# Token mixing by masked scores per batch in place of a convolution of head products, in a fused block on one core

## The chip, the core and the metric

One NeuronCore of a Trainium2 chip runs the whole program. Its engines are PE (TensorE, matmuls into PSUM), DVE (VectorE), ACT (ScalarE), POOL (GpSimd, which reads no PSUM here) and SP (SyncE, which issues the DMAs). Each engine runs its own instructions in order and waits on semaphores. The metric is device microseconds of one launch.

## The reference

Everything is fp32. With x of 16 x 128 x 256 (batch b, channel, position l), 128 channels are 16 groups h of 8 heads i. LN is a layer norm over the 256 positions without weights.

```python
def _L0_xattn_ref(v, k, bias, x1, x2, num_heads):
    vr = v.reshape(B, H, num_heads, L)
    x1r = x1.reshape(B, H, num_heads, L)
    x2r = x2.reshape(B, H, num_heads, L)
    kv = vr[:, :, :, None, :] * x2r[:, :, None, :, :]
    k_f = jnp.fft.rfft(k.astype(jnp.float32), n=fft_size)
    y = jnp.fft.irfft(jnp.fft.rfft(kv, n=fft_size) * k_f[None, :, None, None, :], n=fft_size)[..., :L]
    skip = bias.astype(jnp.float32).reshape(H, num_heads)[None, :, :, None, None]
    y = y + kv * skip
    out = jnp.einsum('bhijl,bhil->bhjl', y, x1r)
...
    g = jnp.einsum('th,ih->ti', xf, gate_w) * gate_s
    u = jnp.einsum('th,ih->ti', xf, up_w) * up_s
    hdn = jax.nn.silu(g) * u
    out = jnp.einsum('ti,hi->th', hdn, down_w) * down_s
...
x = x + jnp.tanh(g_xattn[0]) * _L0_xattn_ref(_layernorm(x, axis=-1), L0_xattn_k, fside_S2_0, ctx_2048, ctx_2048, 8)
x = x + jnp.tanh(g_ffn[0]) * _L0_ffn_ref(_layernorm(x, axis=-1), ...)
```

So per batch and group, with v = LN(x), c = ctx and T the 256 x 256 causal Toeplitz matrix of the group's filter: out[j, l] = sum over i of c[i, l] * sum over m of T[m, l] v[i, m] c[j, m], plus a skip term. There are 64 products of heads (i, j). The feed-forward part (FFN) has 704 inner units and works on pairs of tiles.

## The kernel before

A tile is one group h: 128 partitions hold (batch, head), 256 positions lie along the free axis. Sixteen tiles run through a software pipeline. `run(i, k)` on each engine does step k: token mixing of tile k, preparation of tile k+1 and k+2, and half of the FFN of the pair before (even steps: units 0 to 3, odd steps: units 4 and 5 and the down product). Steps -2 to 5 and the last four are written out, those between run in a hardware loop of four steps.

Token mixing of a tile: `turn_v` transposes v; POOL's `products` (L307) makes `kv`, 1024 columns for (i, batch, j), in each of two blocks of 128 positions; ACT and DVE split it into `kv_hi` and `kv_lo`, and T likewise, since a matmul in fp32r keeps only part of the mantissa; PE's `convolve` multiplies by T (three matmuls a product: high times high, high times low, low times high) into the PSUM tensor `conv`; DVE's `times_c` multiplies by c into `z`; `halve` adds two halves of z on DVE or POOL; PE's `sum_heads` (L791) turns z back and sums the heads into `out_ps`. `sum_skip` (L850) is one matmul in plain fp32. `residual1` gives `x1`; statistics on DVE, `inverse_std` on POOL and `center2`, `normalize2` on ACT give its layer norm `xn`, which `turn_x` transposes; `xT_high` and `xT_low` split it for the FFN. `unit` is gate and up for 128 inner units (12 matmuls of 256 columns, 6 for the last), then `silu` on ACT, `times_up` on DVE, `h_high` on ACT, `h_low` on POOL, and `down` (36 matmuls of 256 columns a pair).

All PSUM is in use: `conv` four banks, `unit_ps` two, `turn_ps` and `out_ps` one each.

## Time and profile before

| what | value |
|---|---|
| median of 3 runs | 243.27 us (243.23 to 244.94) |
| span of the profiled execution | 241.0 us |
| PE busy | 211.7 us (88%) |
| DVE busy | 201.9 us (84%) |
| POOL busy | 200.3 us (83%) |
| ACT busy | 129.7 us (54%) |
| DMA moved | 13.02 MB, mean 54 GB/s |

The span runs from the first to the last instruction of one execution. Busy times of PE overlap (a matmul's row includes its way through the array), so distances between starts tell PE's pace. A group's row gives the count, the busy time in all, the mean of one, and what ended the idle time ahead of it.

### The profile page before, as it was taken

What the parts mean: (1) busy time and instruction counts of PE and PEld (TensorE: products, weight loads), DVE (VectorE), ACT (ScalarE), POOL (GpSimd) and SP (SyncE); (2) the same over time, 40 slices, a digit from 0 to 9 for tenths busy, and PEclk for the clock granted to TensorE, in tenths of its full rate; (3) what the DMA queues carried; (4) which work ended last, traced back from release to release, by engine and by line L of the source; (5) the groups of instructions that cost most, each with busy time, mean ns of one, the idle gap of its engine ahead of it and who ended that gap; (6) DMA issues with size and microseconds to landing.
All of it is one profiled execution on the core that took longest, in us unless ns stands there. A gap on an engine that the chain in (4) does not pass through costs nothing.

```text
span 241.0 us, 4434 instructions
## 1 busy us (share of the span) xinstructions
PE 211.7 (88%) x1372; PEld 187.8 (78%) x1372; DVE 201.9 (84%) x375; ACT 129.7 (54%) x259; POOL 200.3 (83%) x170
## 2 busy tenths in 40 slices
PE   1679867996998998899988998899898998899895
PEld 1657745995978887799878887898788887799795
DVE  4699997997798989978998899989998898887332
ACT  3445753855565763477365754476365654262361
POOL 4988999799999998899899997999899996781050
PEclk9999998999999999999999999999999999999999
DMA  5940202020030203020120203020210001000101
GB/s 183 381 168 0 87 0 91 1 90 0 6 126 3 87 1 131 3 89 0 52 82 15 76 0 131 0 87 0 87 44 0 0 0 46 1 1 3 44 0 44
DMA packets 5936, 13.02 MB, mean 54 GB/s; under 512 B 736, under 2 KB 3744, under 8 KB 5792
## 3 DMA queue, kind: packets, MB, share of 16 engines
q1 hardware_dynamic: 5920, 12.82, 15.3%
q8 instruction: 8, 0.13, 0.2%
q14 instruction: 8, 0.07, 0.1%
HBM read 10.72 MB, written 2.10 MB: 53 GB/s over the span
## 4 chain that ended last, share of the span: by engine, by line
POOL 52%; issue 21%; PE 12%; DVE 7%; ACT 5%; DMA 1%; POOLq 1%; ACTq 0%
POOL kv L315 17%; POOL h_lo L346 8%; POOL xs L340 7%; POOL rstd L304 7%; POOL T_lo L323 5%; POOL vbc L332 5%; DVE kv_lo L610 2%; PE unit_ps L757 2%; PE unit_ps L759 2%; PE unit_ps L758 2%; ACT kv_hi L461 1%; DVE v L592 1%; DVE z L619 1%; DVE wd L685 1%; DMA ins<-packed 1%
## 5 line engine op out<-in xcount | busy, mean ns | idle before, releaser
L315 POOL TENSOR_TENSOR kv<-vT,ins 128x1024 f32<-128x1024 f32 x32 | 76.1, 2377 | 0.4 <-ACT vT L454 0.4
L610 DVE TENSOR_TENSOR kv_lo<-kv,kv_hi 128x1024 fp32r<-128x1024 f32 x32 | 55.1, 1723 | 1.1
L757 PE MATMUL unit_ps<-xT_hi,wgu_hi 128*128 128x256 f32 x176 | 52.3, 297 | 0.9 <-DVE xT_lo L654 0.9
L346 POOL TENSOR_TENSOR h_lo<-h,h_hi 128x256 fp32r<-128x256 f32 x40 | 37.9, 950 | 14.5 <-ACT h_hi L491 14.5
L759 PE MATMUL unit_ps<-xT_hi,wgu_lo 128*128 128x256 f32 x176 | 49.4, 281 | 0.0
L758 PE MATMUL unit_ps<-xT_lo,wgu_hi 128*128 128x256 f32 x176 | 49.3, 280 | 0.0
L619 DVE TENSOR_TENSOR z<-conv,ins 128x1024 f32<-128x1024 f32 x32 | 38.9, 1216 | 3.8 <-PE conv L759 3.8
L757 PE MATMUL conv<-kv_hi,T_hi 128*128 128x512 f32 x96 | 40.6, 423 | 1.6 <-DVE kv_lo L610 1.6
L759 PE MATMUL conv<-kv_hi,T_lo 128*128 128x512 f32 x96 | 38.8, 404 | 0.0
L758 PE MATMUL conv<-kv_lo,T_hi 128*128 128x512 f32 x96 | 38.7, 403 | 0.0
L304 POOL TENSOR_TENSOR rstd<-var_eps,minus_half 128x1 f32<-128x1 f32 x32 | 26.2, 821 | 14.2 <-DVE var_eps L584 13.5
L664 DVE SCALAR_TENSOR_TENSOR h<-unit_ps,scal,gate 128x256 f32<-128x256 f32 (+1 forms) x48 | 23.1, 481 | 16.5 <-ACT gate L485 14.0
L491 ACT ACTIVATE h_hi<-h 128x256 fp32r<-128x256 f32 (+1 forms) x48 | 19.8, 412 | 31.0 <-DVE h L664 31.0
L461 ACT ACTIVATE kv_hi<-kv 128x1024 fp32r<-128x1024 f32 x32 | 33.7, 1054 | 4.3 <-POOL kv L315 4.1
L757 PEld LDWEIGHTS unit_ps<-xT_hi,wgu_hi 128*128 128x128 f32 x176 | 33.2, 188 | 1.9 <-DVE xT_lo L654 1.2
L758 PEld LDWEIGHTS unit_ps<-xT_lo,wgu_hi 128*128 128x128 f32 x176 | 33.2, 189 | 0.7
L759 PEld LDWEIGHTS unit_ps<-xT_hi,wgu_lo 128*128 128x128 f32 x176 | 33.1, 188 | 0.0
L485 ACT ACTIVATE gate<-unit_ps,scal 128x256 f32<-128x256 f32 (+1 forms) x48 | 22.5, 469 | 15.1 <-PE unit_ps L759 14.8
L890 PE MATMUL unit_ps<-wd_hi,h_hi 128*128 128x256 f32 x84 | 26.7, 318 | 1.8 <-DVE h_lo L671 1.8
L791 PE MATMUL out_ps<-ident,z 128*128 128x128 f32 x152 | 22.6, 278 | 5.8 <-DVE z L202 5.1
L791 PEld LDWEIGHTS out_ps<-ident,z 128*128 128x128 f32 x152 | 17.1, 140 | 8.9 <-DVE z L202 6.3
L202 DVE TENSOR_TENSOR z<-z 128x512 f32<-128x512 f32 x20 | 23.2, 1160 | 0.7
(79 smaller groups left out, 420.4 us busy)
## 6 DMA issues: line engine op xcount, KB each, us to landing
ins<-packed SPq DMA_DIRECT2D x15, 514.0 KB, 3.2
out<-res SPq DMA_DIRECT2D x16, 128.0 KB, 1.7
wgu<-gate_up SPq DMA_DIRECT2D x1, 1408.0 KB, 9.6
wd<-down SPq DMA_DIRECT2D x1, 640.0 KB, 5.6
ins<-packed SPq DMA_DIRECT2D x1, 386.0 KB, 3.3
ins<-packed SPq DMA_DIRECT2D x1, 128.0 KB, 2.2
wd_s<-down_s SPq DMA_DIRECT2D x1, 128.0 KB, 6.4
wd<-down SPq DMA_DIRECT2D x1, 64.0 KB, 6.0
```

Of the source, the lines that this page charges most:

```text
L202: ops.tensor_tensor(z[:, m, 0:PAIRS // 2], z[:, m, 0:PAIRS // 2], z[:, m, PAIRS // 2:PAIRS], ALU.add).then_inc(z_halved[m], 1)
L304: nc.gpsimd.tensor_tensor(rstd[:, which, :], var_eps[:, which, :], minus_half[:, :], ALU.pow).then_inc(ready, 1)
L315: nc.gpsimd.tensor_tensor(by_ibj(kv[:, m, :]), over_j(vT[:, k % 2, m * P:(m + 1) * P]), c_T(k, m).rearrange("p (b j) -> p b j", j=NH).unsq ...
L346: nc.gpsimd.tensor_tensor(h_lo[:, u, :], h[:, u % 2, :], h_hi[:, u, :].bitcast(F32), ALU.subtract).then_inc(h_lo_ready, 1)
L461: nc.scalar.activation(kv_hi[:, k % 2, m, :], kv[:, m, :], ACT.Copy).then_inc(kv_hi_ready, 1)
L610: nc.vector.tensor_tensor(kv_lo[:, k % 2, m, :], kv[:, m, :], kv_hi[:, k % 2, m, :].bitcast(F32), ALU.subtract).then_inc(kv_lo_ready, 1)
L619: nc.vector.tensor_tensor(by_ibj(z[:, m, :]), by_ibj(conv[:, m, :]), over_j(c_T(k, m)), ALU.mult).then_inc(z_ready, 1)
L757: nc.tensor.matmul(dest, w_hi, a_hi, start=first, stop=False)
L758: nc.tensor.matmul(dest, w_hi, a_lo, start=False, stop=False)
L759: return nc.tensor.matmul(dest, w_lo, a_hi, start=False, stop=last)
L791: last = nc.tensor.matmul(out_ps[:, lb * P:(lb + 1) * P], z[:, lb, n * P:(n + 1) * P], ident[:, :], start=(n == 0), stop=(n == heads - 1), ...
L890: nc.tensor.matmul(dest, h_hi[:, u, sl], wd_hi[:, u, :], start=(u == 0), stop=False)
```

## The change

The sum over heads is taken first. G[m, l] = sum over i of v[i, m] c[i, l] (the scores of a batch, contraction over 8 heads) is multiplied with T[m, l], and out[j, l] = sum over m of c[j, m] (G * T)[m, l]. The pieces:

- v and c are split in high and low parts, and eight DMAs a tile from SBUF to SBUF (`stack_c`, `stack_v`) lay four products (high and low of either) below each other, so that 8 heads x 4 products fill 32 partitions. Rows are now ordered by batch group, so the loads and stores rearrange.
- `scores` computes G in three waves, each on four strips of 32 rows of PE: two waves of 8 matmuls of 256 columns (positions m below 128) and one of 16 of 128 columns. G has four banks, `g_ps`, for one wave at a time.
- Masking with T: `mask_most` on DVE takes three banks from PSUM, `take_quarter` on ACT copies the fourth, `mask_quarter` on POOL multiplies it.
- `mix` multiplies by c in plain fp32, with 32 output columns (`cT_wide`, c spread with zeros between, by ACT's `spread_cT`), on four strips of 32 columns: 16 matmuls of 256 columns and 16 of 128.
- Gone: `turn_v`, `copy_vT`, `products`, `kv_high`, `kv_low`, T's split, `convolve`, `times_c`, `halve`, `sum_heads`.
- The pipeline is written out, 19 steps without a loop. Token mixing of tile k is in step k, layer norm 2 and `turn_x` of tile k-1 too, units 0 to 3 of a pair in the odd step three later, units 4, 5 and down in the next even one. Gate, up and down weights are issued later, behind the stacks of tiles 0 and 1. The statistics lose the `carrier` copy. `xs` and the FFN's transposed input have two buffers.

```diff
-PAIRS = NH * B * NH
+QUAD = 32
+RG = P // QUAD
+BQ = B // RG
+STACK = 4
+WAVES = 3
...
+V_PART = (0, 0, 1, 1)
+C_PART = (0, 1, 0, 1)
...
-            def products(i, k, m):
-                if not has(i, k):
-                    return
-                if m == 0:
-                    pool.wait_ge(vT_ready, count(i, k, 1, 1))
-                need(pool, kv_lo_ready, count(i, k - 1, MB, m + 1))
-                nc.gpsimd.tensor_tensor(by_ibj(kv[:, m, :]), over_j(vT[:, k % 2, m * P:(m + 1) * P]),
-                                        c_T(k, m).rearrange("p (b j) -> p b j", j=NH).unsqueeze(1)
-                                        .broadcast_to([P, NH, B, NH]), ALU.mult).then_inc(kv_ready, 1)
...
-            def convolve(i, k, lb):
-                if not has(i, k):
-                    return
-                if lb == 0:
-                    pe.wait_ge(T_lo_ready, count(i, k, 1, 1))
-                pe.wait_ge(kv_lo_ready, count(i, k, MB, lb + 1))
-                need(pe, z_ready, count(i, k - 1, MB, lb + 1))
-                for half in range(PAIRS // BANK):
-                    sl = slice(half * BANK, (half + 1) * BANK)
-                    for m in range(lb + 1):
-                        cols = slice((lb - m) * P, (lb - m + 1) * P)
-                        last = split_product(conv[:, lb, sl], T_hi[:, k % 2, cols], T_lo[:, k % 2, cols],
-                                             kv_hi[:, k % 2, m, sl], kv_lo[:, k % 2, m, sl], m == 0, m == lb)
-                last.then_inc(conv_done, 1)
...
+            def stack_c(h):
+                if not is_tile(h):
+                    return
+                sp.wait_ge(c_lo_ready, h + 1)
+                if h >= 2:
+                    sp.wait_ge(g_done, waves(h - 2, WAVES - 1))
+                for s in range(STACK):
+                    sp.dma_start(c_stk[s::STACK, h % 2, :, :].bitcast(F32),
+                                 c_sp[:, h % 2, C_PART[s], :].bitcast(F32)
+                                 ).then_inc(c_stacked[h % 2], 16)
...
+            def mask_quarter(h, w):
+                if not is_tile(h):
+                    return
+                pool.wait_ge(quarter_out, waves(h, w))
+                n = BANK // (L if w < 2 else P)
+                nc.gpsimd.tensor_tensor(by_batch(A[:, w, RG - 1, :], w), by_batch(Gs[:, w, :], w),
+                                        T(h, w).unsqueeze(1).broadcast_to([P, n, BANK // n]), ALU.mult
+                                        ).then_inc(quarter_masked, 1)
...
+            def take_quarter(h, w):
+                if not is_tile(h):
+                    return
+                act.wait_ge(g_done, waves(h, w))
+                if h >= 1:
+                    act.wait_ge(quarter_masked, waves(h - 1, w))
+                nc.scalar.activation(Gs[:, w, :], g_ps[:, RG - 1, :], ACT.Copy).then_inc(quarter_out, 1)
...
+            def mask_most(h, w):
+                if not is_tile(h):
+                    return
+                dve.wait_ge(g_done, waves(h, w))
+                n = (RG - 1) * BANK // (L if w < 2 else P)
+                nc.vector.tensor_tensor(by_batch(A[:, w, 0:RG - 1, :].rearrange("p r n -> p (r n)"), w),
+                                        by_batch(g_ps[:, 0:RG - 1, :].rearrange("p r n -> p (r n)"), w),
+                                        T(h, w).unsqueeze(1).broadcast_to([P, n, (RG - 1) * BANK // n]), ALU.mult
+                                        ).then_inc(most_masked, 1)
...
+            def scores(h, w):
+                if not is_tile(h):
+                    return
+                if w == 0:
+                    pe.wait_ge(c_stacked[h % 2], landed(h))
+                    pe.wait_ge(v_stacked[h % 2], landed(h))
+                if waves(h, w) > 1:
+                    pe.wait_ge(most_masked, waves(h, w) - 1)
+                    pe.wait_ge(quarter_out, waves(h, w) - 1)
+                m = slice(0, P) if w < 2 else slice(P, L)
+                l = slice(0, L) if w < 2 else slice(P, L)
+                width = l.stop - l.start
+                for n in range(BANK // width):
+                    bq = 2 * w + n if w < 2 else n
+                    for rg in range(RG):
+                        rows = slice(rg * QUAD, (rg + 1) * QUAD)
+                        last = nc.tensor.matmul(g_ps[:, rg, n * width:(n + 1) * width], v_stk[rows, h % 2, bq, m],
+                                                c_stk[rows, h % 2, bq, l], start=True, stop=True)
+                last.then_inc(g_done, 1)
...
+            def mix(h):
+                if not is_tile(h):
+                    return
+                pe.wait_ge(cT_ready, h + 1)
+                pe.wait_ge(most_masked, waves(h, WAVES - 1))
+                pe.wait_ge(quarter_masked, waves(h, WAVES - 1))
+                if h >= 1:
+                    pe.wait_ge(x1_ready, h)
+                for mb in range(MB):
+                    for bq in range(BQ):
+                        w, n, width = (bq // 2, bq % 2, L) if mb == 0 else (2, bq, P)
+                        for rg in range(RG):
+                            w_at = cT_wide[:, h % 2, mb * B + bq * RG + rg, BQ - 1 - bq:BQ - 1 - bq + QUAD]
+                            last = nc.tensor.matmul(out_ps[rg * QUAD:(rg + 1) * QUAD, mb * P:L], w_at,
+                                                    A[:, w, rg, n * width:(n + 1) * width],
+                                                    start=(mb == 0 and bq == 0), stop=(mb == MB - 1 and bq == BQ - 1))
+                last.then_inc(mix_done, 1)
...
+            for k in range(LAST + 1):
+                stack_c(k + 2)
+                stack_v(k + 2)
+                load(k + 4)
+                if second_half(k) is not None:
+                    store(second_half(k))
...
+            for k in range(LAST + 1):
+                a, b = first_half(k), second_half(k)
+                take_quarter(k, 0)
+                if a is not None:
+                    silu(a, 0)
+                if b is not None:
+                    silu(b, 4)
+                c_high(k + 2)
+                if a is not None:
+                    h_high(a, 0)
+                if b is not None:
+                    h_high(b, 4)
+                    silu(b, 5)
+                take_quarter(k, 1)
+                if a is not None:
+                    silu(a, 1)
+                if b is not None:
+                    h_high(b, 5)
+                spread_cT(k + 1)
+                center2(k - 1)
+                if a is not None:
+                    h_high(a, 1)
+                take_quarter(k, 2)
+                center1(k + 2)
+                normalize2(k - 1)
+                if a is not None:
+                    silu(a, 2)
+                normalize1(k + 2)
+                v_high(k + 2)
+                xT_high(k - 1)
+                if a is not None:
+                    h_high(a, 2)
...
+            for k in range(LAST + 1):
+                a, b = first_half(k), second_half(k)
+                residual1(k - 1)
+                mask_most(k, 0)
+                if a is not None:
+                    times_up(a, 0)
+                if b is not None:
+                    times_up(b, 4)
                 if k == 0:
+                    skip_product(0)
+                mask_most(k, 1)
+                if b is not None:
+                    times_up(b, 5)
+                statistics2(k - 1)
+                statistics1(k + 2)
+                if b is not None:
+                    h_low_rest(b)
+                if a is not None:
+                    times_up(a, 1)
+                skip_product(k + 1)
+                mask_most(k, 2)
+                if a is not None:
...
+            for k in range(LAST + 1):
+                a, b = first_half(k), second_half(k)
+                scores(k, 0)
                 if k == 0:
+                    sum_skip(0)
+                if a is not None:
+                    unit(a, 0)
+                if b is not None:
+                    unit(b, 4)
+                    unit(b, 5)
+                sum_skip(k + 1)
+                scores(k, 1)
+                if a is not None:
+                    unit(a, 1)
+                if b is not None:
+                    down(b, 0, range(0, 4))
+                scores(k, 2)
+                if a is not None:
+                    unit(a, 2)
+                turn_x(k - 1)
+                if a is not None:
+                    unit(a, 3)
+                if b is not None:
+                    down(b, 0, range(4, NU))
+                    down(b, 1, range(0, NU))
+                mix(k)
```

PE's instructions before, around the end of a tile's convolution (`conv` from the split kv and T, then `out_ps` from z, the turn of v, the first FFN unit):

```order
L757 MATMUL conv<-kv_hi,T_hi 128x512
L758 MATMUL conv<-kv_lo,T_hi 128x512
L759 MATMUL conv<-kv_hi,T_lo 128x512
L791 MATMUL out_ps<-ident,z 128x128 [waits x1_ready,z_halved0]
L791 MATMUL out_ps<-ident,z 128x128 x3
L812 MATMUL turn_ps<-ident,v 128x128 [waits skip_ready,v_ready]
L812 MATMUL turn_ps<-ident,v 128x128
L757 MATMUL unit_ps<-xT_hi,wgu_hi 128x256 [waits h_ready]
```

And now, one whole step without FFN work (step 2: scores into `g_ps`, skip sum, turn of xn, mix into `out_ps`):

```order
L729 MATMUL g_ps<-c_stk,v_stk 128x256 [waits most_masked,quarter_out,v_stacked0,c_stacked0]
L729 MATMUL g_ps<-c_stk,v_stk 128x256 x7
L772 MATMUL turn_ps<-vbc,same_b 128x256 [waits xT_lo_ready,vbc_ready]
L729 MATMUL g_ps<-c_stk,v_stk 128x256 [waits quarter_out,most_masked]
L729 MATMUL g_ps<-c_stk,v_stk 128x256 x7
L729 MATMUL g_ps<-c_stk,v_stk 128x128 [waits quarter_out,most_masked]
L729 MATMUL g_ps<-c_stk,v_stk 128x128 x15
L758 MATMUL turn_ps<-ident,xn 128x128 [waits skip_ready,xn_ready]
L758 MATMUL turn_ps<-ident,xn 128x128
L747 MATMUL out_ps<-A,cT_wide 32x256 [waits quarter_masked,x1_ready,most_masked,cT_ready]
L747 MATMUL out_ps<-A,cT_wide 32x256 x15
L747 MATMUL out_ps<-A,cT_wide 32x128 x16
```

The convolution has gone; three score waves each wait for the masks of the wave before, and the mix waits for all masks and stands behind the turn of xn.

DVE's instructions before, in an odd step (`z` from conv, its halving, FFN and the low parts, then the residual):

```order
L619 TENSOR_TENSOR z<-conv,ins 128x1024 [waits mix_done,conv_done]
L202 TENSOR_TENSOR z<-z 128x512 [waits z_ready]
L664 SCALAR_TENSOR_TENSOR h<-unit_ps,scal,gate 128x256 [waits h_lo_ready,silu_ready]
L619 TENSOR_TENSOR z<-conv,ins 128x1024 [waits mix_done,conv_done]
L202 TENSOR_TENSOR z<-z 128x512 [waits z_ready]
L664 SCALAR_TENSOR_TENSOR h<-unit_ps,scal,gate 64x256 [waits h_lo_ready,silu_ready]
L654 TENSOR_TENSOR xT_lo<-turn_ps,xT_hi 128x2x128 [waits xT_hi_ready]
L671 TENSOR_TENSOR h_lo<-h,h_hi 64x256 [waits h_hi_ready]
L610 TENSOR_TENSOR kv_lo<-kv,kv_hi 128x1024 [waits kv_hi_ready]
L638 SCALAR_TENSOR_TENSOR x<-out_ps,tanh_g,xs 128x256 [waits xs_ready,mix_done]
```

And now in an odd step, from the second mask to the third (`A` from `g_ps` and T, which lies in `ins`):

```order
L586 TENSOR_TENSOR A<-g_ps,ins 128x1536 [waits g_done]
L566 BN_STATS stats<-x 128x6 [waits x1_ready]
L568 BN_AGGR mv<-stats 128x2 [waits stats2_done]
L572 TENSOR_SCALAR neg_mean<-mv 128x1 [waits aggr2_done,xn_ready]
L573 TENSOR_SCALAR var_eps<-mv 128x1
L552 BN_STATS stats<-ins 128x6 [waits in_loaded1]
L554 BN_AGGR mv<-stats 128x2 [waits stats1_done]
L558 TENSOR_SCALAR neg_mean<-mv 128x1 [waits aggr1_done,v_ready]
L559 TENSOR_SCALAR var_eps<-mv 128x1
L630 SCALAR_TENSOR_TENSOR h<-unit_ps,scal,gate 128x256 [waits silu_ready]
L599 SCALAR_TENSOR_TENSOR skip<-turn_ps,tanh_g,ins 128x256 [waits xs_ready,skip_done]
L586 TENSOR_TENSOR A<-g_ps,ins 128x1536 [waits g_done]
```

Two statistics, one `times_up` and the skip product now lie between two masks.

ACT's instructions before, in an even step (`gate` is silu, `xn` the layer norm 2):

```order
L461 ACTIVATE kv_hi<-kv 128x1024 [waits conv_done,kv_ready]
L491 ACTIVATE h_hi<-h 128x256 [waits h_ready]
L485 ACTIVATE gate<-unit_ps,scal 128x256 [waits h_ready,unit_done]
L438 ACTIVATE xn<-x,neg_mean 128x256 [waits xT_done,ln2_step]
L491 ACTIVATE h_hi<-h 128x256 [waits h_ready]
L485 ACTIVATE gate<-unit_ps,scal 128x256 [waits h_ready,unit_done]
L446 ACTIVATE xn<-xn,rstd 128x256 [waits ln2_ready,centered2]
```

And now in an odd step (`Gs` is the quarter copy, `cT_wide` the spread):

```order
L435 ACTIVATE Gs<-g_ps 128x512 [waits quarter_masked,g_done]
L470 ACTIVATE gate<-unit_ps,scal 128x256 [waits h_ready,unit_done]
L426 ACTIVATE cT_wide<-ins 128x32x8 [waits mix_done,in_loaded2]
L443 ACTIVATE xn<-x,neg_mean 128x256 [waits xT_done,moments2_ready]
L478 ACTIVATE h_hi<-h 128x256 [waits h_ready]
L435 ACTIVATE Gs<-g_ps 128x512 [waits quarter_masked,g_done]
L380 ACTIVATE v<-ins,neg_mean 128x256 [waits v_lo_ready,moments1_ready]
L451 ACTIVATE xn<-xn,rstd 128x256 [waits rstd2_ready,centered2]
L470 ACTIVATE gate<-unit_ps,scal 128x256 [waits h_ready,unit_done]
```

The normalizing of `xn` now stands behind an `h_hi`, the third quarter copy and the centering of another tile's v.

## Rows read from the trace of the kernel before

**Rows 1.** the page: span, and busy time, share and instructions by engine

```profile
span 241.0 us, 4434 instructions
...
PE 211.7 (88%) x1372; PEld 187.8 (78%) x1372; DVE 201.9 (84%) x375; ACT 129.7 (54%) x259; POOL 200.3 (83%) x170
```

**Rows 2.** busy time by stretch, one period: us, then busy (instructions) by engine

```profile
98.58:125.31 26.73, 24.99 (x169) 22.26 (x168) 24.41 (x47) 15.40 (x32) 24.84 (x21) 1.00 0.15 50
```

**Rows 3.** the chain in order of time: start us, us, what

```profile
98.58 3.13 POOL kv L315
...
152.08 3.13 POOL kv L315
```

**Rows 4.** groups by form: xcount | busy us, mean ns | idle before, releaser

```profile
L315 POOL TENSOR_TENSOR kv<-vT,ins 128x1024 f32<-128x1024 f32 x32 | 76.1, 2377 | 0.4 <-ACT vT L454 0.4
...
L610 DVE TENSOR_TENSOR kv_lo<-kv,kv_hi 128x1024 fp32r<-128x1024 f32 x32 | 55.1, 1723 | 1.1
...
L619 DVE TENSOR_TENSOR z<-conv,ins 128x1024 f32<-128x1024 f32 x32 | 38.9, 1216 | 3.8 <-PE conv L759 3.8
...
L461 ACT ACTIVATE kv_hi<-kv 128x1024 fp32r<-128x1024 f32 x32 | 33.7, 1054 | 4.3 <-POOL kv L315 4.1
...
L475 ACT ACTIVATE xT_hi<-turn_ps 128x256 fp32r<-128x256 f32 x16 | 6.2, 385 | 5.1 <-PE turn_ps L829 4.9
...
L850 PE MATMUL turn_ps<-vbc,same_b 128*128 128x256 f32 x32 | 10.7, 418 | 0.4 <-DVE xT_lo L654 0.4
```

**Rows 5.** PE in order of time, steady part: start us, us, engine line op

```profile
104.24 0.60 PE L850 MATMUL turn_ps<-vbc,same_b 128*128 128x256 f32 x2
...
104.48 0.47 PE L757 MATMUL unit_ps<-xT_hi,wgu_hi 128*128 128x256 f32 x1
...
104.79 0.28 PE L758 MATMUL unit_ps<-xT_lo,wgu_hi 128*128 128x256 f32 x1
...
105.96 0.28 PE L759 MATMUL unit_ps<-xT_hi,wgu_lo 128*128 128x256 f32 x1
...
106.31 0.40 PE L758 MATMUL conv<-kv_lo,T_hi 128*128 128x512 f32 x1
...
106.55 0.40 PE L759 MATMUL conv<-kv_hi,T_lo 128*128 128x512 f32 x1
```

**Rows 6.** POOL in order of time, two operations that ran alone

```profile
103.88 0.74 POOL L340 TENSOR_TENSOR xs<-ins,skip 128x256 f32<-128x256 f32 x1
...
107.52 2.16 POOL L315 TENSOR_TENSOR kv<-vT,ins 128x1024 f32<-128x1024 f32 x1
```

**Rows 7.** DVE in order of time, layer norm 2 and what follows it

```profile
104.42 0.43 DVE L577 BATCH_NORM_STATS2 stats<-x 128x6 f32<-128x256 f32 x1
...
105.34 0.48 DVE L664 SCALAR_TENSOR_TENSOR h<-unit_ps,scal,gate 128x256 f32<-128x256 f32 x1
```

**Rows 8.** ACT in order of time, what follows that layer norm's statistics

```profile
105.48 0.51 ACT L438 ACTIVATE xn<-x,neg_mean 128x256 f32<-128x256 f32 x1 [0.39 <-DVE var_eps L584]
```

**Rows 9.** all engines in order of time, the start (SPq: DMA issues)

```profile
4.78 0.41 DVE L592 TENSOR_SCALAR v<-ins,mv,rstd 128x256 f32<-128x256 f32 x1 [0.74 <-POOL rstd L304]
...
5.15 0.43 SPq L261 DMA_DIRECT2D wgu<-gate_up  x1
...
13.69 0.63 PE L758 MATMUL conv<-kv_lo,T_hi 128*128 128x512 f32 x1
...
14.12 0.63 PE L759 MATMUL conv<-kv_hi,T_lo 128*128 128x512 f32 x1
...
24.55 2.64 ACT L494 ACTIVATE wgu_hi<-wgu 128x1408 fp32r<-128x1408 f32 x2
```

**Rows 10.** DMA issues: xcount, KB each, median us to landing

```profile
out<-res SPq DMA_DIRECT2D x16, 128.0 KB, 1.7
...
wgu<-gate_up SPq DMA_DIRECT2D x1, 1408.0 KB, 9.6
```

**Rows 11.** DVE in order of time, the end

```profile
238.22 0.42 DVE L679 TENSOR_TENSOR res<-conv,x 128x256 f32<-128x256 f32 x1
```

More of the change, by code:

```diff
@@ L463, in T_high @@
[L463 to L475 removed]
+                act.wait_ge(xT_done, h + 1)
```

982 lines of the change are left out of this document (402 added, 580 removed).

## The prediction

> **What bounds the kernel now.** I read the page first, then one steady stretch, then the chain of waits. Three engines are close together: PE, DVE and POOL are busy 88%, 84% and 83% of the span [rows 1], and in one period of 26.73 us, which is two tiles, PE is busy 24.99, POOL 24.84, DVE 24.41 [rows 2]. The chain that ended last runs through POOL's product `kv`, 2.4 us each, 32 times [rows 4]; one starts at 98.58, and its like two periods on at 152.08 [rows 3]: 26.75 a period. So no single engine could be relieved alone: a change must take work off PE, DVE and POOL together. This one does. What the reader must then see is whether the new order of waits lets the engines use the room.
>
> **What goes.** PE: 288 convolution matmuls of 512 columns; they start 0.23 us apart [rows 5], so 4.1 us a tile, and the transposes that summed the heads. DVE: `kv_lo` 55.1 and `z` 38.9 us in all, and most of the halving; POOL: `kv` 76.1; ACT: `kv_hi` 33.7 [rows 4]. Per tile that is over 5.9 us of DVE, over 4.8 of POOL and 2.1 of ACT.
>
> **What comes, by engine, per tile.** DVE: three masks of 128x1536, reading PSUM. The trace has 256 columns of PSUM in 0.48 (`h` [rows 7]) and 1024 in 1.216 (`z` [rows 4]), so 0.96 ns a column and 1.70 us each, 5.1 in all. POOL: three quarter masks; 256 columns take 0.74 alone and 1024 take 2.16 [rows 6], so 1.2 each; plus `c_low`, `v_low` 1.5. ACT: three copies of 512 columns, 0.38 for 256 plus 256 at 0.87 ns (`kv_hi` against `xT_hi` [rows 4]), 0.6 each, and three copies of 256 at 0.4. SP: eight copies of 128 KB to stack the split operands, three loads, one store; an issue holds SP 0.43 us [rows 9], so 5.2 us a tile. Busy sums stay at about 10 us a tile for DVE, 11 for POOL, under those of before: none of these is the new bound. The copies add 1 MB a tile, some 100 GB/s with the loads, where the weights alone came at 1408 KB in 9.6 us, 147 GB/s [rows 10]; they are issued a step ahead, so I cost them at nothing, and at about 4 us a tile if that cover fails (issue plus the 1.7 us that 128 KB took to land [rows 10]).
>
> PE scores: 8, 8 and 16 matmuls on four row strips. Nothing in the trace is row-tiled. Upper bound, no overlap: 0.117 us apart as the 256-column ones (104.79 to 105.96 is ten of them [rows 5]), 0.94 for a wave; lower bound, four at once: 0.25. I take 0.5 for a wave of 8 (each still loads 128 weight columns) and 1.0 for 16, and 0.2 for drain and semaphore. PE mix: 32 fp32 matmuls, 16 of 256 columns and 16 of 128, onto four column strips. The only fp32 matmul of the trace, L850, is two rows each (32 for 16 tiles [rows 4]), their first start at 104.24, and the next full-rate pair of matmuls starts at 104.48 (held up) and 104.79 [rows 5]: two passes of some 0.213 each, two cycles a column. Call the mix of a tile m. If strips do not overlap, m = 16 x 0.427 + 16 x 0.213 = 10.2. If four overlap fully, m = 2.6. The instruction list of PE shows strip after strip, and each matmul becomes two passes on one strip; the second must wait until the first has streamed, and if starts stay in order the next strip's first pass can run only beside the second: one pass time per matmul, m = 16 x 0.213 + 16 x 0.107 = 5.1. I take this.
>
> The Trainium skill (TensorE: Matmul & The Clock Gate, Part 3, Measured speedup vs the span model) gives 2.38 times for three column strips; an estimate of m by that page is 10.2/2.38 = 4.3, or less with four strips. No run here shows it yet, and I go by the two rows of L850 for each matmul.
>
> **The new chain of a step.** There is one score buffer, so S0, mask, S1, mask, S2, mask, mix are serial, and the next S0 stands behind mix on PE. Counted from the start of S0, in an odd step (four FFN units on PE): S0 done 0.7, first mask to 2.4, S1 to 3.1 (a unit of 1.4 = 12 x 0.117 and the skip matmul 0.43 fit beside the mask), second mask to 4.8. Then DVE, in order: two statistics, each 0.85 (0.92 from 104.42 to 105.34 [rows 7], less the `carrier` copy 0.07), to 6.5; `times_up` to 7.0; ACT `h_high` 0.4 to 7.4, the third quarter copy 0.55 to 7.95, `center1` 0.45 and `normalize2` 0.5 to 8.9 (one such row is 0.51, and starts about 0.1 after its statistics [rows 7, 8]); PE: turn of xn 0.3, last unit 1.4: mix starts at 10.7. The third mask is long done (7.0 + 0.4 + 1.7 = 9.1), the quarter too (7.95 + 1.2 + 0.1 = 9.3). In an even step: S0 0.5, units 4 and 5 2.13, skip 0.43, so S1 done 3.8 and second mask to 5.5; `times_up` 0.4, statistics 1.7 to 7.6, `center1` and `normalize2` to 8.8, turn to 9.2, then 24 down matmuls 2.8: mix starts at 12.0. So **two tiles take 22.7 + 2m: 32.9 us against 26.7**, though PE has work for only 17.3 + 2m = 27.5 of it (scores 2 x 2.0, 102 FFN matmuls at 0.117, 11.9, skip sums 0.9, turns 0.5). PE stands while DVE and ACT work through the layer norms, DVE stands while PE mixes.
>
> The Trainium skill (TensorEngine Tiling (Array Packing), PSUM Bottleneck) says that tiling speeds up TensorE and leaves the emptying of PSUM as it was. By this rule the gain on PE comes back as mask time; the rule speaks against the change, and the 5.1 us of mask rows per tile above are what it would be here.
>
> **Start.** The first `v` starts at 4.78, as before [rows 9]. Then split on ACT and POOL, eight issues of 0.43 and some 2 us of landing: first S0 near 12. Step 0 has no layer norm 2: mix from 20.1 to 25.2. ACT waits in step 0 for the gate and up weights, now issued behind both stacks at about 17 instead of 5.15 [rows 9], and landing after 9.6 us [rows 10] or somewhat less, 25.5; 2.64 of `wgu_hi` [rows 9] follows, so S1 of tile 1 comes at 29.6, its mix at 35.9 to 41.0. Step 2: 8.8 + 5.1 to 54.9; the weight splits on DVE (`wgu_lo`, `wd_lo`) end a little later and cost 0.7. Step 3 begins at 55.6. PE will be slow at the start: before, the 512-column rows at 13.7 and 14.1 stand 0.43 apart [rows 9], which is 1.2 GHz, against 0.23 later. For slow first mixes I add 3.
>
> **Sum.** 58.6, plus steps 3 to 15: 7 x 10.7 + 6 x 12.0 + 13 x 5.1 = 213.2, plus the three FFN steps at the end: 8.4 (residual, both statistics links, turn, 24 down matmuls), 5.8 (four units), 7.6 (units, down, residual), and 2.8 from the last residual to the end of the span, 238.22 to 241.0 [rows 11], in all 24.6. Span 296.4. The median of the runs, 243.27, is 2.3 above the profiled span of 241.0: **298.7, say 298 us**, slower by 23%.
>
> **Rivals.**
> B, the column strips overlap fully, m near 2.6 to 3.3. For it: one buffer of PSUM quarters is written by each strip alone. Against: two passes in a row on each strip. Sixteen mixes are 2.5 shorter, less what hides in the start: 262 us (to 272 at 3.3). Still slower, by the layer-norm part of the chain.
> C, fp32 strips don't overlap: m = 10.2, 16 x 5.1 more, less 3: 377 us. For it: no row of this trace shows any overlap of two matmuls' streams. Against: nothing in rows.
> D, the other side: the chain does not bind, since ACT and DVE come to their layer-norm work earlier than I have it (h_high or center1 need not wait the way I order them), and PE's own work sets the pace: 17.3 + 2 x 2.6 = 22.5 for two tiles. With 77 for head and tail at that m, 6.5 x 22.5 gives 223 span, 226 us. It decides once two tiles take under 25.2, since head and tail then leave 241 - 77. For it: before, PE is busy 24.99 of 26.73 with chains as long. Against: the in-order queues above; every link has a row.
>
> **How the numbers follow.** My forecast 0.55, B 0.25, C 0.10, D 0.10. The forecast's own range: scores with no overlap (+0.8 a step, 13) and 64 unhidden weight loads of 32 columns in a mix (up to 1.6 a tile, 25) raise it to 340, handoffs 3% less lower it to 288. With B the low end is 250, if my chain is 0.7 us a step too long there as well. Range 250 to 345, leaving out C and D. A change of 1% is about what a measurement of this kernel can tell. Faster holds only D and a little less: 0.09; same 0.02; slower 0.89.
>
> **What would show it.** Two tiles every 33 us; PE rows of the mix in pairs about 0.21 apart (0.05 would be B, 0.43 serial); PE waiting for ACT's xn ahead of the turn in each step, and DVE waiting for the mix ahead of `residual1`, 3 to 4 us each time; DVE and POOL busy under 70%; first scores near 12 us, a gap in tile 1 behind `wgu_hi`. I am wrong in the chain if PE's turn never waits for xn; wrong in m if the mix rows tell another spacing; wrong in the copies if PE waits for DMA ahead of S0.

## The result, and the profile after

The changed kernel takes 279.67 us (median of 4 runs, 277.78 to 281.51) against 243.88 us for the kernel before (4 runs, 243.23 to 244.94): 1.146 times the time, 95% interval 1.138 to 1.154. The prediction was 298, 250 to 345, slower. The four launches of this kernel lie in two pairs, at 278 us with a mean granted clock of 0.883 and at 281.4 us with 0.866, and the profile below is of one of the faster pair, 278.14 us.

The page after, span and busy times (against [rows 1]), the clock in tenths over 40 slices, and the DMA total:

```profile
span 276.4 us, 6443 instructions
...
PE 214.8 (78%) x2448; PEld 177.3 (64%) x2448; DVE 169.7 (61%) x309; ACT 132.9 (48%) x291; POOL 160.6 (58%) x192
...
PEclk9755959599979999899869996999869997999799
...
DMA packets 28990, 30.01 MB, mean 109 GB/s; under 512 B 5344, under 2 KB 24864, under 8 KB 28832
```

DVE and POOL have lost 32 and 40 us of work, as the change intended, and the span has grown by 35. No engine is near full: time went into waiting. Before, the PEclk line was all 9s but for one 8; after, it falls again and again. One stretch of before and after, by the windows view (columns as in [rows 2]: engines' busy time, granted clock, DMA share, GB/s), before first:

```profile
125.00:180.00 55.00, 51.34 (x348) 45.98 (x348) 50.32 (x94) 31.27 (x66) 51.14 (x42) 1.00 0.14 48
```

```profile
125.00:180.00 55.00, 47.08 (x560) 39.23 (x559) 33.76 (x62) 26.56 (x62) 32.70 (x40) 0.88 0.34 108
```

The new groups of the page after (columns as in [rows 4]):

```profile
L330 POOL TENSOR_TENSOR A<-Gs,ins 128x512 f32<-128x512 f32 x48 | 61.5, 1281 | 59.8 <-ACT Gs L435 59.8
L586 DVE TENSOR_TENSOR A<-g_ps,ins 128x1536 f32<-128x1536 f32 x48 | 84.1, 1753 | 12.5 <-PE g_ps L729 12.5
L435 ACT ACTIVATE Gs<-g_ps 128x512 f32<-128x512 f32 x48 | 28.3, 589 | 69.7 <-PE g_ps L729 69.6
...
L710 PE MATMUL unit_ps<-wd_hi,h_lo 128*128 128x256 f32 x96 | 32.7, 341 | 0.0
```

Masks, quarter masks and copies cost 1.75, 1.28 and 0.59 us; the prediction had 1.70, 1.2 and 0.6. The last row is a down matmul: its mean of 341 ns stands above the 280 of a full-rate one. Who waits for whom after (engine and line waited for: us in all, times, longest us):

```profile
DVE x L609 <- PE out_ps L747: 30.7, 15, 2.6
...
PE turn_ps L758 <- ACT xn L451: 17.9, 11, 2.3
PE turn_ps L758 <- DVE skip L599: 13.9, 5, 2.8
```

PE's wait ahead of the turn of xn, 31.8 us in 16 steps, is the wait that the prediction put at the centre, and DVE's wait for the mix is its other half. Both are 2 us in the mean, not the 3 to 4 us of the prediction's list of signs. PE in order of time, one odd step's end and one even step (start us, us, engine, line; in brackets the idle time ahead and its releaser):

```profile
124.04 0.44 PE L758 MATMUL turn_ps<-ident,xn 128*128 128x128 f32 x2 [1.60 <-ACT xn L451]
...
125.81 2.81 PE L747 MATMUL out_ps<-A,cT_wide 128*32 128x256 f32 x64
128.55 0.51 PE L729 MATMUL g_ps<-c_stk,v_stk 32*128 32x256 f32 x8
...
134.10 0.67 PE L729 MATMUL g_ps<-c_stk,v_stk 32*128 32x128 f32 x16 [0.24 <-DVE A L586]
137.55 0.66 PE L758 MATMUL turn_ps<-ident,xn 128*128 128x128 f32 x2 [2.78 <-DVE skip L599]
...
138.23 0.41 PE L709 MATMUL unit_ps<-wd_lo,h_hi 128*128 128x256 f32 x1
138.44 0.41 PE L710 MATMUL unit_ps<-wd_hi,h_lo 128*128 128x256 f32 x1
```

Three things are to be seen. The mix of a tile, 64 rows for 32 fp32 matmuls, lasts 125.81 to 128.55: **m = 2.74 us**, not 5.1; that is 0.043 us a row. PE then stands 2.78 us ahead of the turn. And the down matmuls behind that stand start 0.21 us apart and not 0.117: half the full pace, as the 512-column rows at 0.43 in [rows 9] are half of 0.23. The next mix starts at 143.26, so the 24 down matmuls took 5.4 us where 2.8 stood in the sum. The granted clock of just these stretches:

```profile
131.70:137.50 5.80, 2.83 (x37) 2.32 (x36) 4.80 (x13) 4.35 (x10) 4.09 (x6) 0.91 0.52 164
137.50:143.30 5.80, 5.75 (x30) 5.55 (x32) 2.33 (x3) 1.50 (x4) 3.12 (x4) 0.50 0.36 120
143.30:149.00 5.70, 5.70 (x96) 4.14 (x95) 2.93 (x4) 1.38 (x3) 1.28 (x1) 1.00 0.20 54
```

0.50 is the 1.2 GHz level. PE was busy 2.83 of the 5.80 us ahead of the fall, all but continuously through the slow stretch, and was back at 2.4 GHz in the next one. The Trainium skill (TensorE: Matmul & The Clock Gate, Part 1) says that a monitor gates the clock by how busy TensorE has lately been, at two levels only; 0.50 and 1.00 agree.

DVE in the same even step, and the one row of ACT that normalizes xn, show why the turn comes so late:

```profile
132.29 1.76 DVE L586 TENSOR_TENSOR A<-g_ps,ins 128x1536 f32<-128x1536 f32 x1 [0.60 <-PE g_ps L729]
134.08 0.49 DVE L630 SCALAR_TENSOR_TENSOR h<-unit_ps,scal,gate 64x256 f32<-64x256 f32 x1
134.60 0.43 DVE L566 BATCH_NORM_STATS2 stats<-x 128x6 f32<-128x256 f32 x1
...
135.48 0.42 DVE L552 BATCH_NORM_STATS2 stats<-ins 128x6 f32<-128x256 f32 x1
...
136.92 0.48 DVE L599 SCALAR_TENSOR_TENSOR skip<-turn_ps,tanh_g,ins 128x256 f32<-128x256 f32 x1
137.32 1.75 DVE L586 TENSOR_TENSOR A<-g_ps,ins 128x1536 f32<-128x1536 f32 x1
...
136.89 0.50 ACT L451 ACTIVATE xn<-xn,rstd 128x256 f32<-128x256 f32 x1
```

Mask, `times_up`, the statistics of xn, the statistics of the tile two ahead, `skip`: one queue. ACT's `xn` ends at 137.39 and `skip` at 137.40, so the turn waits for both alike (the skip product must have left `turn_ps`), and the releaser named is the later by a hair. Counted from S0 at 128.55 the links end at 5.5 (second mask) and 8.8 (xn): both are the prediction's numbers.

### The profile page after: what moved, and what is told of

Same layout as the page of the kernel before. It is cut to its first block, busy times and chain, and to the rows that moved or that the text cites. A ratio compares the mean times of both kernels' runs of the same rounds, so it can differ in the third digit from the quotient of the medians.

```text
span 276.4 us, 6443 instructions
## 1 busy us (share of the span) xinstructions
PE 214.8 (78%) x2448; PEld 177.3 (64%) x2448; DVE 169.7 (61%) x309; ACT 132.9 (48%) x291; POOL 160.6 (58%) x192
## 4 chain that ended last, share of the span: by engine, by line
PE 51%; DVE 21%; issue 9%; ACT 7%; SPq 6%; DMA 4%; POOL 1%; DVEq 0%; ACTq 0%
PE out_ps L747 16%; PE unit_ps L708 10%; PE unit_ps L710 9%; PE unit_ps L709 9%; DVE A L586 7%; DVE h L630 4%; PE g_ps L729 3%; DMA wgu<-gate_up 3%; PE turn_ps L758 3%; DVE stats L566 2%; ACT gate L470 2%; SPq L222 2%; SPq L233 2%; DVE stats L552 2%; ACT xn L451 1%
## 5 line engine op out<-in xcount | busy, mean ns | idle before, releaser
L330 POOL TENSOR_TENSOR A<-Gs,ins 128x512 f32<-128x512 f32 x48 | 61.5, 1281 | 59.8 <-ACT Gs L435 59.8
L586 DVE TENSOR_TENSOR A<-g_ps,ins 128x1536 f32<-128x1536 f32 x48 | 84.1, 1753 | 12.5 <-PE g_ps L729 12.5
L435 ACT ACTIVATE Gs<-g_ps 128x512 f32<-128x512 f32 x48 | 28.3, 589 | 69.7 <-PE g_ps L729 69.6
L747 PE MATMUL out_ps<-A,cT_wide 128*32 128x128 f32 (+1 forms) x1024 | 49.4, 348 | 3.8 <-POOL A L330 2.4
L747 PEld LDWEIGHTS out_ps<-A,cT_wide 128*32 128x32 f32 x1024 | 31.7, 116 | 20.3 <-issue 9.8
L338 POOL TENSOR_TENSOR h_lo<-h,h_hi 128x256 fp32r<-128x256 f32 x40 | 29.4, 736 | 24.2 <-ACT h_hi L478 24.1
L729 PE MATMUL g_ps<-c_stk,v_stk 32*128 32x128 f32 (+1 forms) x512 | 28.4, 319 | 19.1 <-DVE A L586 10.7
L729 PEld LDWEIGHTS g_ps<-c_stk,v_stk 32*128 32x128 f32 x512 | 19.4, 196 | 31.2 <-DVE A L586 16.7
L758 PE MATMUL turn_ps<-ident,xn 128*128 128x128 f32 x32 | 8.4, 351 | 31.8 <-ACT xn L451 17.9
L709 PE MATMUL unit_ps<-wd_lo,h_hi 128*128 128x256 f32 x96 | 32.8, 342 | 0.0
L710 PE MATMUL unit_ps<-wd_hi,h_lo 128*128 128x256 f32 x96 | 32.7, 341 | 0.0
L609 DVE SCALAR_TENSOR_TENSOR x<-out_ps,tanh_g,xs 128x256 f32<-128x256 f32 x16 | 7.7, 483 | 30.7 <-PE out_ps L747 30.7
```

The costliest lines, as they stand in the source:

```text
L330: nc.gpsimd.tensor_tensor(by_batch(A[:, w, RG - 1, :], w), by_batch(Gs[:, w, :], w), T(h, w).unsqueeze(1).broadcast_to([P, n, BANK // n]), ...
L338: nc.gpsimd.tensor_tensor(h_lo[:, u, :], h_all[:, u % 2, :], h_hi[:, u, :].bitcast(F32), ALU.subtract).then_inc(h_lo_ready, 1)
L435: nc.scalar.activation(Gs[:, w, :], g_ps[:, RG - 1, :], ACT.Copy).then_inc(quarter_out, 1)
L586: nc.vector.tensor_tensor(by_batch(A[:, w, 0:RG - 1, :].rearrange("p r n -> p (r n)"), w), by_batch(g_ps[:, 0:RG - 1, :].rearrange("p r n ...
L709: nc.tensor.matmul(dest, w_hi, a_lo, start=False, stop=False)
L710: return nc.tensor.matmul(dest, w_lo, a_hi, start=False, stop=last)
```

## The experiments

Two questions: does the in-order layer-norm chain (theory N) or the mask work (M) or the stack copies (called D in that run's expectation, which is not the prediction's rival D) set the pace, and what does a mix cost?

**Turn late.** PE's code alone.

```diff
-                turn_x(k - 1)
                 if a is not None:
...
                     down(b, 1, range(0, NU))
+                turn_x(k - 1)
                 mix(k)
```

> The changed kernel with the turn of xn moved on PE behind the last FFN unit (odd steps) or behind the down product (even steps), just ahead of the mix. Theory N (the wait for layer norm 2 ahead of the turn, 1.6 us in odd and 2.8 us in even steps, sets the start of the mix): the FFN work now lies in that wait, 1.4 us less in an odd step and 1.5 to 2.5 in an even one, and with shorter stands PE keeps 2.4 GHz more often; 279.7 falls to 250 to 260 us. Rival M (the masks and the emptying of PSUM set the pace, the third mask lies just ahead of the mix anyway): within 5 us of 279.7.

258.82 us, ratio 1.064 (1.058 to 1.071): 21 us back for moving two matmuls a step. PE's units and down matmuls had been standing behind a turn that nothing needs before the next step; the slow clock behind those stands is part of the 21. In even steps a stand of 1.63 us remained, now with another releaser. Behind two of these five the clock fell, behind the other three it didn't (PE in order of time, one of either kind):

```profile
78.47 0.39 PE L708 MATMUL unit_ps<-wd_hi,h_hi 128*128 128x256 f32 x1 [1.63 <-DVE h_lo L636]
78.69 0.28 PE L709 MATMUL unit_ps<-wd_lo,h_hi 128*128 128x256 f32 x1
...
105.02 0.58 PE L708 MATMUL unit_ps<-wd_hi,h_hi 128*128 128x256 f32 x1 [1.63 <-DVE h_lo L636]
105.40 0.41 PE L709 MATMUL unit_ps<-wd_lo,h_hi 128*128 128x256 f32 x1
```

**Warm.** Junk matmuls fill PE's stand; the turn stays where it is.

```diff
+                if 2 < k < H:
+                    pe.wait_ge(x1_ready, k)
+                    keep_warm(6 if a is not None else 11)
                 turn_x(k - 1)
```

> The changed kernel with junk fp32 matmuls of 128 columns (6 in odd, 11 in even steps from step 3) put into PE's stand ahead of the turn of xn; they write out_ps, which is free then and is overwritten by the mix. Theory C (PE's clock falls to 1.2 GHz in the stand of the even steps, and 24 down matmuls at 0.213 instead of 0.117 cost 2.3 us in some six of them): down matmuls at 0.117 in all steps, 265 to 270 us. Rival (the clock falls for another reason, or the junk only delays the turn): 279 to 285 us.

268.23 us, 1.103 (1.098 to 1.107). No wait was shortened, only the clock kept:

```profile
132.07 2.72 PE L815 MATMUL out_ps<-ident 128*128 128x128 f32 x22
134.93 0.41 PE L758 MATMUL turn_ps<-ident,xn 128*128 128x128 f32 x2
...
138.14 2.81 PE L747 MATMUL out_ps<-A,cT_wide 128*32 128x256 f32 x64
```

Turn to mix is 3.2 us here (134.93 to 138.14) and 5.7 in the changed kernel. Even steps 4 to 12 take 14.95 to 14.99 us from mix to mix here, in place of 16.4 to 17.5, and odd ones 13.27 as before. The slow clock behind the stands costs 11.4 us in all, a third of the loss.

**Statistics late.** The statistics and centering of tile k + 2 go behind the third mask, on DVE, POOL and ACT (ACT's part and DVE's shown).

```diff
-                take_quarter(k, 2)
-                center1(k + 2)
                 normalize2(k - 1)
+                take_quarter(k, 2)
                 if a is not None:
                     silu(a, 2)
+                center1(k + 2)
...
-                statistics1(k + 2)
...
                 mask_most(k, 2)
+                statistics1(k + 2)
```

> The changed kernel with the preparation of tile k+2 moved out of the layer-norm chain: its statistics on DVE behind the third mask, its centering on ACT behind normalize2 and the third quarter copy, its rstd on POOL behind the third quarter mask. Theory N: xn comes 0.9 us (statistics) plus 0.9 us (centering and quarter copy) earlier in each step, the third mask 0.9 us earlier; 1.5 to 2 us a step, 13 steps, and fewer slow-clock matmuls: 250 to 262 us. Rival M (masks set the pace): the third mask is 0.9 us earlier, 13 x 0.9, 268 us.

266.63 us, 1.095 (1.091 to 1.099): 13 us back. That lies outside the 250 to 262 of N and near the 268 of M, so by its number this run doesn't speak for N. Its steps do: odd ones fell from 13.26 to 11.78 us, as N has it, with no wait left ahead of the turn. Even ones kept a stand of 2.31 us, and all but one of them some of the slow clock, and fell by only 0.9 us in the mean; the start took 1.5 us more:

```profile
133.26 0.69 PE L758 MATMUL turn_ps<-ident,xn 128*128 128x128 f32 x2 [2.31 <-ACT xn L451]
...
133.96 0.41 PE L709 MATMUL unit_ps<-wd_lo,h_hi 128*128 128x256 f32 x1
```

Shortening the chain by one statistics link doesn't take the stand away; putting the turn behind PE's other work takes away most of it.

**Both late.** The two edits together.

> Both orders at once: the turn of xn just ahead of the mix, and the preparation of tile k+2 behind the third mask. Alone they gave 258.8 and 266.6. Theory N (both shorten one chain, through xn): with the turn late, xn no longer binds, and what is left of the second edit is the third mask and the low part of the last unit 0.9 us earlier in each step, which end the mix's and the down product's wait now (0.54 and 1.63 us): 13 x 0.5 to 0.9 less than 258.8, and fewer slow-clock matmuls: 245 to 252 us. Rival (gains simply add up, 20.9 and 13.0 off 279.7): 246 us; rival (the first edit already took all there was): 258 to 259.

251.46 us, 1.029 (1.024 to 1.035): 28.2 back, 6 less than the 34 that the two gave apart, so they share a part, and inside the 245 to 252 of N. The same stretch as above:

```profile
125.00:180.00 55.00, 51.33 (x648) 42.83 (x646) 42.61 (x82) 34.70 (x79) 42.50 (x51) 1.00 0.44 145
```

PE is busy as before the change, DVE and POOL 8 us less in 55, and the clock holds. Mixes of steps 7 and 9 start at 119.73 and 145.10: two tiles in 25.4 us, less than the 26.75 of [rows 3]. The scheme wins in the steady part and loses elsewhere.

**Mask twice.** One more mask-sized DVE operation a tile, result unused.

```diff
+                if w == 2:
+                    nc.vector.tensor_tensor(by_batch(scrap[:, :], w),
+                                            by_batch(g_ps[:, 0:RG - 1, :].rearrange("p r n -> p (r n)"), w),
+                                            T(h, w).unsqueeze(1).broadcast_to([P, n, (RG - 1) * BANK // n]), ALU.mult)
                 nc.vector.tensor_tensor(by_batch(A[:, w, 0:RG - 1, :].rearrange("p r n -> p (r n)"), w),
```

> The changed kernel with a second, unused multiply of 128x1536 from PSUM on DVE ahead of each third mask: 1.75 us more of mask work on DVE a tile, 28 us in all. Theory N (the third mask ends 1 to 2 us ahead of the mix, which xn and the FFN hold): up to 6 us more, 280 to 286, less where the longer step lets nothing else slip. Rival M (masks and the emptying of PSUM set the pace): 16 x 1.75 = 28 us more, 307 us.

281.12 us, 1.156 (1.148 to 1.164) against 1.146: 28 us more DVE work (16 x 1.75) and 1.5 us more time. The 1.5 is not the price of the masks: two effects meet in it. In steps 0 to 2 the mix now waits for the third mask:

```profile
54.84 5.29 PE L752 MATMUL out_ps<-A,cT_wide 128*32 128x256 f32 x64 [2.19 <-DVE A L591]
```

This mix starts at 54.84 us, in the changed kernel at 51.23: 3.6 us. Step 3 adds 1.1, and six odd steps 0.27 each. Against these 6.3 us the even steps took 4.8 us less, as fewer of their down matmuls ran at 1.2 GHz (step 6 took 15.03 us here and 16.42 there). So over three quarters of the added 28 us were hidden, and M's 307 falls. From step 4 on the third mask runs all but wholly beside PE's units and down product. The first two masks were not tested: they stand between the score waves, some 3.5 us of each step of the chain, and the rule that the prediction weighed (the Trainium skill, TensorEngine Tiling (Array Packing), PSUM Bottleneck) is answered for the third alone.

**No stack copies** beyond those of tiles 0 and 1, so the scores of the other 14 come from old data.

```diff
+                if h >= 2:
+                    return
                 sp.wait_ge(c_lo_ready, h + 1)
-                if h >= 2:
-                    sp.wait_ge(g_done, waves(h - 2, WAVES - 1))
```

> The changed kernel with the SBUF-to-SBUF stacking copies for tiles 0 and 1 only; later tiles multiply the stacks of those two, so the scores of 14 tiles are of other data. 112 DMAs of 128 KB (14.7 MB) go. Theory N (the copies land a step ahead and are hidden): within 2 us of 279.7. Rival D (they hold up scores, loads or the engines' memory traffic): 265 us or less.

279.38 us. Three of its four launches took 279.09 to 281.94 us at a granted clock of 0.865 to 0.877, the fourth 272.10 at 0.912. No trace of that one was kept, so the whole time doesn't settle a small effect. The trace of the 279.09 us launch is firmer:

```profile
DMA packets 12861, 15.32 MB, mean 55 GB/s; under 512 B 3552, under 2 KB 8736, under 8 KB 12704
...
67.50 2.81 PE L747 MATMUL out_ps<-A,cT_wide 128*32 128x256 f32 x64
83.95 2.81 PE L747 MATMUL out_ps<-A,cT_wide 128*32 128x256 f32 x64
97.22 2.81 PE L747 MATMUL out_ps<-A,cT_wide 128*32 128x256 f32 x64
```

Half the traffic is gone, and the steps keep their lengths, 16.45 and 13.27 us where the changed kernel has 16.48 and 13.25. In the steady part the copies are hidden. Those of tiles 0 and 1, which are on the way to the first scores, were not taken away.

**Mix serial**, strip after strip instead of in turn:

```diff
-                for mb in range(MB):
-                    for bq in range(BQ):
-                        w, n, width = (bq // 2, bq % 2, L) if mb == 0 else (2, bq, P)
-                        for rg in range(RG):
+                for rg in range(RG):
+                    for mb in range(MB):
+                        for bq in range(BQ):
+                            w, n, width = (bq // 2, bq % 2, L) if mb == 0 else (2, bq, P)
```

> The changed kernel with the mix's matmuls in another order: all of one strip of 32 columns, then all of the next, so that neighbours in the queue are on the same strip. Same work. Theory S (the 2.74 us of a mix come from strips that stream side by side, both passes of a matmul included): a mix of 10.2 us, 16 x 7.5 = 120 us more, 385 to 400 us. Rival (passes of an fp32 matmul onto 32 columns are simply shorter than the full-width ones, 0.043 us each, whatever the order): still 2.7 us, 279 us.

379.24 us, 1.558 (1.552 to 1.563), under the 385 to 400 expected, as the mix took 9.3 us and not 10.2. And **two strips**, 0 and 1 in turn through the whole mix, then 2 and 3:

```diff
+                for pair, mb, bq in [(pair, mb, bq) for pair in range(2) for mb in range(MB) for bq in range(BQ)]:
...
-                        for rg in range(RG):
+                        for rg in range(2 * pair, 2 * pair + 2):
```

> The changed kernel with the mix in two halves: first strips 0 and 1 in turn, then strips 2 and 3. Theory P (each strip has its own queue of passes, so the time is that of the longest strip among those in turn): half the overlap, a mix of 9.3 / 2 = 4.7 us against 2.74, 16 x 1.9 = 31 us more, some 311 us. Theory S of my prediction (a pass can only run beside the one before it): 4.7 to 5.1 too, but then four strips would not have given 2.74. Rival (four strips overlap only because their weights load side by side): 3 to 4 us a mix.

310.78 us, 1.274 (1.270 to 1.277), as expected. The mix of the one and of the other:

```profile
129.67 9.37 PE L747 MATMUL out_ps<-A,cT_wide 128*32 128x256 f32 x64
138.97 0.51 PE L729 MATMUL g_ps<-c_stk,v_stk 32*128 32x256 f32 x8
```

```profile
107.62 5.00 PE L746 MATMUL out_ps<-A,cT_wide 128*32 128x256 f32 x64
112.55 0.51 PE L729 MATMUL g_ps<-c_stk,v_stk 32*128 32x256 f32 x8
```

9.3, 4.9 and 2.74 us for one, two and four strips side by side: 1.9 and 3.4 times. If a matmul's second pass held back the next strip, four in turn would be no better than 5.1, and no better than two in turn. They are: the times fall nearly as if each strip had a queue of its own for both passes, which is a reading of three totals and not seen row by row. The Trainium skill (TensorE: Matmul & The Clock Gate, Part 3, Measured speedup vs the span model) gives 2.38 for three column strips; 3.4 for four here is in line with it, and applied as the prediction had it, 9.3/2.38 would have been 3.9.

**Start.** ACT's and DVE's splits of the FFN weights a step later.

```diff
+                if k == 1:
                     act.wait_ge(wgu_loaded, 16)
...
-                if k == 1:
-                    gate_up_low(0)
                 if k == 2:
+                    gate_up_low(0)
                     gate_up_low(1)
+                if k == 3:
```

> The changed kernel with ACT's high parts of the gate and up weights one step later (end of step 1, not of step 0), their low parts on DVE both in step 2 and the low part of the down weights in step 3. Theory (ACT, standing for the weights at the end of step 0, holds the quarter copy of tile 1, 2.57 us of PE's wait there, and the quarter mask of tile 0): 2 to 4 us off the start, 276 to 278 us. Rival (the work moves into steps 1 to 3, where DVE and ACT are on the path): 279 to 282.

277.25 us (274.56 to 280.03) against 279.67: inconclusive, the runs of either overlap. The traces tell more: the mix of step 3 starts at 65.73 us against 66.41, so the start gave 0.7 us and not 2 to 4. The rest of the 3.6 us between the two spans is nearly all granted clock. In step 6 the same stand as in the changed kernel was followed by no slow matmul:

```profile
107.20 0.41 PE L758 MATMUL turn_ps<-ident,xn 128*128 128x128 f32 x2 [2.78 <-DVE skip L599]
...
110.41 2.81 PE L747 MATMUL out_ps<-A,cT_wide 128*32 128x256 f32 x64
```

That step took 14.96 us, where the changed kernel's took 16.42.

**All late**, this edit on top of both late:

> Both orders (turn of xn late, preparation of tile k+2 late) and the weights' high and low parts a step later. Theory (the start loses 2 to 4 us behind ACT's wait for the weights, and that is apart from the steady chain): 251.5 less 2 to 4, 247.5 to 249.5 us. Rival (in the shorter steps the weights' work lands on the path of steps 2 and 3): 251 to 254.

249.85 us, 1.024 (1.022 to 1.027), 1.6 less than both late, and just above the 247.5 to 249.5 expected; the intervals of the two ratios overlap.

**Down order and a warm start**, on top of all late: all of the down product that needs units 0 to 3 first, and junk matmuls in steps 0 to 2.

```diff
-                    down(b, 0, range(4, NU))
-                    down(b, 1, range(0, NU))
+                    down(b, 1, range(0, 4))
+                    down(b, 0, range(4, NU))
+                    down(b, 1, range(4, NU))
```

> As e9_all, with two more edits on PE: twelve down matmuls of the second tile go ahead of the two parts of the first that wait for the last unit's low part (0.75 us of wait in even steps), and four junk fp32 matmuls fill each wait in steps 0 to 2 (first mixes 4.4, 4.1 and 4.4 us at 1.2 GHz against 2.74). Theory (both waits are on the path): 6 x 0.7 plus 2 to 5 us off e9_all, 240 to 245 us. Rival (the third mask and the quarter mask hold the mix anyway in even steps): 246 to 248. Against before: about equal.

248.77 us, 1.020 (1.017 to 1.022): above both the 240 to 245 of the theory and the 246 to 248 of its rival. The down product no longer waits for `h_lo`, but the mix does in its place, for POOL's quarter:

```profile
81.63 2.81 PE L747 MATMUL out_ps<-A,cT_wide 128*32 128x256 f32 x64 [1.06 <-POOL A L330]
```

**Quarter first**, on top of that: the third quarter's copy and mask ahead of centering and `h_low`.

```diff
+                take_quarter(k, 2)
                 center2(k - 1)
                 if a is not None:
                     h_high(a, 1)
                 normalize2(k - 1)
-                take_quarter(k, 2)
...
+                mask_quarter(k, 2)
                 if k == 0:
                     add_skip(0)
```

> As e10_best, whose mix now waits 1.06 us in even and 0.26 us in odd steps for POOL's third quarter mask, not for xn. The third quarter copy goes ahead of the centering of xn on ACT, and the third quarter mask right behind the layer-norm rstd on POOL. Theory (one chain after the other becomes the last; this one now ends last): 7 x 0.26 plus 6 x 1.06, 8 us, and a little at the start, off 248.8: 239 to 243 us, just under before (243.5). Rival (xn, delayed by the copy, or DVE's third mask ends at the same time and takes its place): 245 to 249 us.

247.55 us, 1.015 (1.010 to 1.020): the best version found. That is above the 239 to 243 of the theory and inside the 245 to 249 of its rival. POOL's wait went, and what is left is PE's own work, with a short wait for DVE's mask, as the rival had it:

```profile
69.61 2.81 PE L747 MATMUL out_ps<-A,cT_wide 128*32 128x256 f32 x64
...
132.35 2.81 PE L747 MATMUL out_ps<-A,cT_wide 128*32 128x256 f32 x64 [0.24 <-DVE A L586]
...
218.51 2.81 PE L747 MATMUL out_ps<-A,cT_wide 128*32 128x256 f32 x64
```

From the mix of step 3, at 69.61, to that of step 15, at 218.51, are 148.9 us for 12 tiles; 12 tiles of before take 6 x 26.75 = 160.5. The rest of the span is 246.2 - 148.9 = 97.3 here and 241.0 - 160.5 = 80.5 before. So the steady part gains 11.6 and the start and end lose 16.8. Part of that loss is this last edit's own: the mix of step 3 came at 66.79 in the version before it, 2.8 us sooner. No version that was run beats the kernel before.

## Why the prediction held, and where it did not

**Held: the chain.** An odd step was 10.7 + m; mix to mix is 13.25 to 13.27 in steps 5 to 13, so 10.5 + 2.74. An even step was 12.0 + m; its links to the turn came as worked out (5.5 and 8.8 from S0). PE waits for xn and DVE for the mix, DVE and POOL are busy under 70%, and the chain is what the late turn breaks. That the turn in even steps waits as long for the skip product was not in the prediction. Its rival D, that the queues would let ACT and DVE come early, fell by the changed kernel's waits.

**Held: the copies, and the third mask.** In the steady part the copies cost nothing on the path, and a doubled third mask cost 6.3 us of its 28, most of them at the start. The first two masks are links of the chain and took the 1.75 us each that stood, as 1.70, in the sum. The first scores came at 13.62 instead of 12, since four issues on SP took 2.54 us and not 4 x 0.43 = 1.7 (all engines in order of time, the start after, against [rows 9]):

```profile
6.91 2.54 SPq L222 DMA_DIRECT2D c_stk<-c_sp  x4
...
9.49 2.53 SPq L233 DMA_DIRECT2D v_stk<-v_sp  x4
...
13.62 0.80 PE L729 MATMUL g_ps<-c_stk,v_stk 32*128 32x256 f32 x8 [5.75 <-DMA v_stk<-v_sp]
```

**Failed: "the next strip's first pass can run only beside the second: one pass time per matmul", m = 5.1.** That step of the sum is wrong by 2.36 us a mix. Rival B, with m at the bound of 2.6, was right on this term, and the two runs of other strip orders show it. The mistake was to set an assumption on the order of starts between two bounds that rows gave.

**Mis-sized: the even step.** 12.0 took the down matmuls at 0.117. Behind PE's stand they ran at 1.2 GHz. Mix to mix, the even steps 4 to 14 took 16.48, 16.42, 17.45, 17.48, 17.46 and 15.75 us instead of 12.0 + 2.74. That is 12.6 us more in all, which neither the forecast nor B had: both had a slow clock only at the start. It explains most of why the time isn't B's 262. The warm run gives the same size, 11.4, and the term itself was right at full clock: step 6 of the start run took 14.96, which is 12.2 + 2.74.

**The account.** In span: up to S0 of step 3, 55.59 instead of 58.6, -3.0. That is itself a difference: the first mix began at 24.08 and not 20.1, and the first three mixes took 4.1 to 4.4 us each where the sum had 5.1 each and 3 for a slow clock. From there to the end of the last mix, 192.9 instead of 213.2: 13 mixes -30.7, even steps +12.6, odd steps -2.4 (1.5 of it step 15), step 3 +0.1. From the last mix to the end, 27.9 instead of 24.6: +3.3; part of it is clock again (0.89 from 245 to 260), the rest wasn't taken apart. Together 296.4 - 20.0 = 276.4. The median lies 3.3 above this span, not 2.3, since the profiled launch, 278.14, lies 1.5 us below the median: 279.7. So the figure of 298 was 18 too high as the sum of one large error and smaller ones the other way. That 12.6 us of slow clock took back part of the 30.7 was luck; that the time came out slower rested on the part that held. The upper end of the forecast's own range, put at 340, adds up to 337 from its terms (298.7 + 13 + 25), which changes nothing here.

**Still open.** What the start and the end of the new scheme cost beside before is only bounded (16.8 us in the best version), not divided. Two score buffers, which would let S0 of the next tile run ahead of the mix, need PSUM that isn't there, and weren't tried.

## What to carry to other kernels

When an engine loses work and its span grows, look for a small instruction that stands in order ahead of large ones and waits for a long chain: moving two transposes a step gave back 21 of 36 us, more than shortening the chain they waited for. A stand of TensorE can cost twice, once as it is and once in the matmuls behind it at half the clock; here that second cost came behind some stands and not behind others of the same length. Issue small tiled matmuls in turn over the strips, and take the steady part, the start and the end as three sums: a scheme can win the first and lose the kernel.
